# Three result gathers in flight instead of four in the combine stage of a mixture-of-experts layer

## The chip, the cores and the metric

The kernel runs on one core of a Trainium2 chip. The metric is device time in microseconds (us), taken on the device from start to end of one execution; lower is better. Engines are named as in the profile: PE (matmul), PEld (its weight loads), DVE (vector), ACT (scalar), POOL (GpSimd), SP (the queue that issues most transfers). Transfers that SP issues run in the profile's queue q1, indirect gathers and scatters that POOL issues run in q0; both share the core's 16 DMA engines.

## The reference, cut to what matters

A decoder block on 16 sequences of 128 tokens with 256 features: sparse self-attention, cross-attention, then a mixture of 64 experts, 8 of them chosen for each token. The change touches only the last step of the mixture, the weighted sum over a token's 8 expert results:

```python
topk_w, topk_idx = lax.top_k(probs, K)                 # K = 8 of E = 64
topk_w = topk_w / jnp.sum(topk_w, axis=-1, keepdims=True)
combine = zeros((T, E)).at[arange(T)[:, None], topk_idx].add(topk_w)
def body(acc, ws):
    gw, uw, dw, c = ws
    hdn = silu(x @ gw) * (x @ uw)
    return acc + c[:, None] * (hdn @ dw), None
expert_out, _ = lax.scan(body, zeros_like(x), (gate_w, up_w, down_w, combine.T))
out = expert_out + sigmoid(x @ shared_expert_gate_w) * shared_out
```

## The kernel before

The mixture is done sparsely. In the cross-attention stage POOL scatters each normalised token row to the slots of its 8 experts in a table `xs` in device memory (L1824, 128 scatters of 128 rows of 1 KB, at most `SENT_AHEAD` = 3 in flight). Then comes the **tile loop**: 192 tiles (`TILES`) of 128 rows each. SP loads tiles two at a time from `xs`, PE turns, multiplies by the expert's up weights (L2247), turns the hidden rows (L2256) and multiplies by the down weights (L2264); ACT copies and applies the gate (L2293, L2299, L2306), DVE multiplies gate and up part (L2325 `hidden_rows`) and moves the turned rows (L2331 `hidden_turned`); SP stores two finished tiles at a time (256 KB) to the table `ys`. SP waits for the tile it stores, and PE waits for both of DVE's steps in every tile.

The **combine stage** lies over the last part of the tile loop and runs on beyond it. Its unit g = 0..127 is one of 16 token blocks r = g // 8 with one of the 8 choices k = g % 8:

- POOL (`combine_pool`, L2403) issues an indirect gather: 128 rows of 1 KB from `ys` into slot g % 32 of the ring `got_rows`. POOL does nothing else in this stage. Its order is fixed in the code: gather 0 to 127.
- DVE (`combine`, L2459) multiplies the slot by the token's weight and adds it to X. While tiles remain, the combine of g is written into DVE's order after the steps of tile 97 + 5g/4 (`COMBINE_AT`), so a wait in it holds up the tile steps behind it. From g = 79 on the combines stand after the last tile. From `ADD_AT` = 104 on, eight `shared_add` operations (L2087) stand between the combines.
- SP stores the output in 8 pieces (L2173), each after the combines of two token blocks.

Three waits hold POOL in this loop: the tiles of the block must be in `ys` (semaphores `y_out0` to `y_out2`, at the first gather of each block), the ring slot must be free (`combined`, from g = 32 on: at a block's first gather, the block four before it must be combined), and gather g - `GOT_AHEAD` must have landed. The landing of gather g counts on semaphore got{g % 4}, four of them:

```python
if g >= GOT_AHEAD:
    got_until(pool, g - GOT_AHEAD)
nc.gpsimd.indirect_dma_start(
    out=got_rows[:, g % GOT_RING, :], out_offset=None, in_=ys[0:T * (E + 8 * r + 8), :],
    in_offset=bass.IndirectOffsetOnAxis(ap=slot_idx[:, r, k:k + 1], axis=0))\
    .then_inc(S(f"got{g % 4}"), 16)
```

DVE waits for a whole block at its first combine, and in the last block for each gather singly:

```python
if k == 0 and r < NS - 1:
    for last in range(8 - GOT_AHEAD, 8):
        got_until(dve, g + last)
if r == NS - 1:
    got_until(dve, g)
```

Of the kernel before, what the change touches and what calls it, by code (L numbers as in the profile page):

```python
# [42 lines left out]
HALVES, PAR = 128, 1  # L43
ROWS_AT, WEIGH_GAP, COMBINE_AT = 20, 6, 97
HIDDEN_AT, ADD_AT = 76, 104
SENT_AHEAD, GOT_AHEAD = 3, 4
CROSS_AT = 64640
XPV_AT = CROSS_AT + 88192
AGAIN = {
# [2625 lines left out]
```

## Time and profile before

| | us |
|---|---|
| median of 3 runs | 948.98 (946.95 to 949.45) |
| the profiled execution's own time | 948.45 |
| its span, from the first to the last instruction | 946.7 |
| first gather of the combine stage starts | 762.72 |
| last gather starts | 938.24 |
| last combine starts | 943.59 |

Times inside the profile count from the start of the span. In a row of the timeline, the bracket at the end tells how long the engine had been idle before the instruction and what ended that. "issue" means that nothing the profile shows was waited for. In the chain of waits, a piece named DMA runs from the start of the instruction that issued the transfer to the landing.

### The profile page before, as it was taken

The page shows a single profiled execution, that of the slowest core. Times are in us where ns is not written, and L with a number is a line of the kernel's source. Part 1 is how long each engine was busy: PE and PEld are TensorE (multiplying, and loading weights), DVE is VectorE, ACT ScalarE, POOL GpSimd, SP SyncE. Part 2 cuts the span into 40 slices and gives each one's busy share as a digit, 9 for nine tenths or more (in the row PEclk, how much of TensorE's full clock was granted, in tenths as well). Part 3 has the DMA queues.
Part 4 walks back from the last instruction along what each step waited for, and adds up shares of the span by engine and source line. Part 5 has one row for each costly group of instructions (what it writes and reads, how often), then busy time and mean ns, then how long its engine had stood idle before and what let it go on. Part 6 is the DMA issues. An engine that isn't in the chain of part 4 may idle for free.

```text
span 946.7 us, 21167 instructions
## 1 busy us (share of the span) xinstructions
PE 804.3 (85%) x6280; PEld 636.0 (67%) x6311; DVE 653.3 (69%) x1963; ACT 534.3 (56%) x1373; POOL 583.2 (62%) x768
## 2 busy tenths in 40 slices
PE   4987999999999999987787778532899999999952
PEld 3766777877777777665554554321889988899841
DVE  6856777787788887798776776550365656777776
ACT  2433676766666767565554555420567776777720
POOL 3686766576665885100665545667679656667675
PEclk9986999999999999998897999755899999999985
DMA  6210121212222111363555876643667789999955
GB/s 162 61 27 9 54 74 54 86 55 85 84 56 85 48 49 36 85 154 102 169 164 161 241 236 220 205 172 132 224 203 220 219 267 299 312 308 311 297 158 163
DMA packets 128908, 143.03 MB, mean 151 GB/s; under 512 B 25619, under 2 KB 114262, under 8 KB 128798
## 3 DMA queue, kind: packets, MB, share of 16 engines
q1 hardware_dynamic: 116510, 108.11, 37.9%
q0 software_dynamic: 12288, 33.57, 11.3%
q8 instruction: 55, 0.90, 0.4%
q14 instruction: 55, 0.45, 0.2%
HBM read 78.54 MB, written 62.93 MB: 149 GB/s over the span
## 4 chain that ended last, share of the span: by engine, by line
PE 20%; DMA 17%; DVE 10%; POOL 8%; issue 5%; ACT 0%; POOLq 0%; SPq 0%; another core or an unknown queue 0%; DVEq 0%; ACTq 0%
DMA xs<-xrow,slot_idx 8%; DMA got_rows<-ys,slot_idx 7%; PE bank L2247 5%; PE bank L2264 4%; POOL got_rows L2403 4%; POOL xs L1824 4%; DVE xmax L1514 4%; PE bank L2237 2%; PE bank L1606 2%; PE bank L1504 1%; PE bank L1581 1%; DVE X L2459 1%; DMA ys<-y_tile 1%; PE bank L2256 1%; DMA ctx_in<-xs 1%
## 5 line engine op out<-in xcount | busy, mean ns | idle before, releaser
L1824 POOL DMA_INDIRECT xs<-xrow,slot_idx x128 | 123.9, 968 | 78.0 <-DMA xs<-xrow,slot_idx 45.3
L2403 POOL DMA_INDIRECT got_rows<-ys,slot_idx x128 | 124.0, 969 | 66.4 <-issue 29.1
L947 ACT ACTIVATE probs<-bank 128x512 f32<-128x512 f32 x192 | 113.9, 604 | 85.2 <-PE bank L759 48.1
L2325 DVE TENSOR_TENSOR hid_s<-gate_s,bank 128x128 f32<-128x128 f32 x192 | 55.2, 288 | 107.5 <-ACT gate_s L2299 106.4
L2247 PE MATMUL bank<-up_res,x_turned 128*128 (+1 forms) x768 | 121.2, 281 | 1.4 <-DVE hid_s L2325 1.0
L2264 PE MATMUL bank<-down_res,hid_t 128*128 (+1 forms) x384 | 115.6, 384 | 0.1
L1681 ACT ACTIVATE probs<-bank 128x512 f32<-128x512 f32 x128 | 75.6, 611 | 66.5 <-PE bank L1581 66.0
L1514 DVE TENSOR_REDUCE xmax<-bank 128x2 f32<-128x512 f32 x128 | 85.2, 687 | 34.2 <-PE bank L1504 34.0
L2247 PEld LDWEIGHTS bank<-up_res,x_turned 128*128 128x128 f32 x768 | 103.6, 196 | 3.2 <-ACT x_turned L2293 1.3
L2293 ACT COPY x_turned<-bank 128x256 f32<-128x256 f32 x192 | 72.5, 378 | 32.6 <-PE bank L2237 32.2
L757 PE MATMUL bank<-query,keys 128*128 128x256 f32 x256 | 82.6, 346 | 0.5 <-ACT probs L947 0.4
L1070 DVE TENSOR_REDUCE blockmax<-bank 128x32 f32<-128x512 f32 x96 | 63.1, 687 | 26.7 <-PE bank L709 25.5
L1504 PE MATMUL bank<-keys_x,query_x 112*128 112x256 f32 x256 | 57.7, 312 | 27.4 <-DVE xmax L1514 27.4
L1504 PEld LDWEIGHTS bank<-keys_x,query_x 112*128 112x128 f32 x256 | 49.0, 205 | 38.2 <-DVE xmax L1514 29.9
L2306 ACT COPY y_tile<-bank 128x256 f32<-128x256 f32 x128 | 47.7, 373 | 41.9 <-PE bank L2264 39.9
L1581 PE MATMUL bank<-query_x,keys_x 114*128 114x512 f32 x128 | 64.8, 506 | 5.2 <-ACT probs L1681 4.0
L2459 DVE SCALAR_TENSOR_TENSOR X<-got_rows,left,X 128x256 f32<-128x256 f32 x128 | 61.6, 481 | 9.3 <-DMA got_rows<-ys,slot_idx 5.9
L2331 DVE TENSOR_SCALAR hid_t<-bank,par 128x128 f32<-128x128 f32 x192 | 66.3, 345 | 0.4
L1221 POOL TENSOR_TENSOR key_a<-keyT,kv_rows 64x512 bf16<-64x512 f32 x16 | 16.6, 1038 | 69.2 <-ACT keyT L900 69.2
L2264 PEld LDWEIGHTS bank<-down_res,hid_t 128*128 128x128 f32 x384 | 58.3, 192 | 0.9 <-issue 0.7
L757 PEld LDWEIGHTS bank<-query,keys 128*128 128x128 f32 x256 | 49.2, 192 | 7.9 <-ACT probs L947 0.9
L2256 PE MATMUL bank<-ident,hid_s 128*128 128x128 f32 x192 | 52.8, 275 | 0.0
(366 smaller groups left out, 2150.4 us busy)
## 6 DMA issues: line engine op xcount, KB each, us to landing
ys<-y_tile SPq DMA_DIRECT2D x64, 256.0 KB
xs<-zero_b SPq DMA_DIRECT2D x16, 512.0 KB, 3.2
ys<-xn SPq DMA_DIRECT2D x32, 256.0 KB
up_res<-in_w_up SPq DMA_DIRECT2D x6, 1280.0 KB, 8.5
keys_x<-key_rows_x SPq DMA_DIRECT2D x32, 192.0 KB
ctx_in<-in_ctx SPq DMA_DIRECT2D x32, 128.0 KB, 2.3
key_rows_x<-ctx_hi SPq DMA_DIRECT2D x256, 16.0 KB, 1.5
query_x<-xq_rows_hi SPq DMA_DIRECT2D x64, 64.0 KB
```

What stands on the lines that cost most here:

```text
L757: nc.tensor.matmul(o, keys[p][:, kvh * 4 + j, :], query[p][:, kvh, 256:512], start=True, stop=False)
L947: nc.scalar.activation(probs[:, u, :], SCORE[u % 2][:], ACT.Exp, scale=SCALE)\
L1504: last = nc.tensor.matmul(max_bank(g)[:, n * D:n * D + D], query_x[s][0:XROWS, k, pair // 2, c * 128:c * 128 + 128], keys_x[s][0:XROWS, k, ...
L1514: nc.vector.tensor_reduce(xmax[b % 2][:, m // 4, hs:hs + 2], max_bank(XH * b + m)[:].rearrange("p (h n) -> p h n", h=2), AX, ALU.max).then ...
L1581: nc.tensor.matmul(XSCORE[n % 2][:].rearrange("p (t m) -> p t m", t=2), keys_x[s][0:XROWS + 2, k, c * 128:c * 128 + 128], query_x[s][0:XRO ...
L1681: nc.scalar.activation(probs4[b % 2][:, u, :], XSCORE[n % 2][:], ACT.Exp, scale=XSCALE)\
L1824: nc.gpsimd.indirect_dma_start(out=xs, out_offset=bass.IndirectOffsetOnAxis(ap=slot_idx[:, r, k:k + 1], axis=0), in_=xrow[r % XROW_RING][: ...
L2247: last = nc.tensor.matmul(bank[2 + j % 2][:, 0:128], x_turned[j % 2][:, c * 128:c * 128 + 128], w[:, 256 * c:256 * c + 192].rearrange("p ( ...
L2264: nc.tensor.matmul(bank[6 + j % 2][:, 0:D], hid_t[j % 3][:], down_weights(j), start=True, stop=True).then_inc(S("tile_down"), 1)
L2293: nc.scalar.copy(x_turned[j % 2][:], bank[j % 2][:, 0:D]).then_inc(S("tile_kept"), 1)
L2403: nc.gpsimd.indirect_dma_start(out=got_rows[:, g % GOT_RING, :], out_offset=None, in_=ys[0:T * (E + 8 * r + 8), :], in_offset=bass.Indirec ...
L2459: nc.vector.scalar_tensor_tensor(X[:, r, :], got_rows[:, g % GOT_RING, :], weigh[:, r, k:k + 1], X[:, r, :], ALU.mult, ALU.add).then_inc(S ...
```

## The change

`GOT_AHEAD` goes from 4 to 3:

```diff
-SENT_AHEAD, GOT_AHEAD = 3, 4
+SENT_AHEAD, GOT_AHEAD = 3, 3
```

No instruction is added, removed or moved; only waits change. POOL, at the start of the combine stage (got0 to got3 are the landings of gathers 0 to 3, 4 to 7 and so on; y_out are the stores of finished tiles). Before:

```order
L2403 DMA got_rows<-ys,slot_idx 128x256 [waits y_out1,y_out2,y_out0,rows_ready]
L2403 DMA got_rows<-ys,slot_idx 128x256 x3
L2403 DMA got_rows<-ys,slot_idx 128x256 [waits got0]
L2403 DMA got_rows<-ys,slot_idx 128x256 [waits got1]
L2403 DMA got_rows<-ys,slot_idx 128x256 [waits got2]
L2403 DMA got_rows<-ys,slot_idx 128x256 [waits got3]
L2403 DMA got_rows<-ys,slot_idx 128x256 [waits y_out2,got0,y_out1,y_out0]
```

And now:

```order
L2403 DMA got_rows<-ys,slot_idx 128x256 [waits y_out1,y_out2,y_out0,rows_ready]
L2403 DMA got_rows<-ys,slot_idx 128x256 x2
L2403 DMA got_rows<-ys,slot_idx 128x256 [waits got0]
L2403 DMA got_rows<-ys,slot_idx 128x256 [waits got1]
L2403 DMA got_rows<-ys,slot_idx 128x256 [waits got2]
L2403 DMA got_rows<-ys,slot_idx 128x256 [waits got3]
L2403 DMA got_rows<-ys,slot_idx 128x256 [waits got0]
L2403 DMA got_rows<-ys,slot_idx 128x256 [waits y_out2,got1,y_out1,y_out0]
```

The fourth gather (g = 3) now waits for the first one's landing, where before the fifth did, and so on through all 128.

On DVE, at the first combine of a block, one of the waits goes (the other name in each row is the previous combine). Before:

```order
L2459 SCALAR_TENSOR_TENSOR X<-got_rows,left,X 128x256 [waits got3,got2,attn_ready,got1,got0]
```

And now:

```order
L2459 SCALAR_TENSOR_TENSOR X<-got_rows,left,X 128x256 [waits got3,attn_ready,got2,got1]
```

The landing it no longer names is that of the block's fifth gather, for which POOL has already waited before it issued the eighth.

## Rows read from the trace of the kernel before

**Rows 1.** The page: busy tenths in 40 slices, PE's granted clock, DMA engines
```profile
PE   4987999999999999987787778532899999999952
POOL 3686766576665885100665545667679656667675
PEclk9986999999999999998897999755899999999985
DMA  6210121212222111363555876643667789999955
```
**Rows 2.** The page: the chain that ended last, shares by line
```profile
DMA xs<-xrow,slot_idx 8%; DMA got_rows<-ys,slot_idx 7%; PE bank L2247 5%; PE bank L2264 4%; POOL got_rows L2403 4%; POOL xs L1824 4%; DVE xmax L1514 4%; PE bank L2237 2%; PE bank L1606 2%; PE bank L1504 1%; PE bank L1581 1%; DVE X L2459 1%; DMA ys<-y_tile 1%; PE bank L2256 1%; DMA ctx_in<-xs 1%
```
**Rows 3.** The chain in order of time, 814 to 940: start, length, what
```profile
814.50 5.13 DMA got_rows<-ys,slot_idx
819.89 5.29 DMA got_rows<-ys,slot_idx
...
838.03 6.38 DMA got_rows<-ys,slot_idx
...
876.44 4.88 DMA got_rows<-ys,slot_idx
881.58 5.63 DMA got_rows<-ys,slot_idx
...
902.55 2.64 DMA got_rows<-ys,slot_idx
...
938.24 2.65 DMA got_rows<-ys,slot_idx
```
**Rows 4.** Timeline of POOL: start, length, instruction, idle before and its end
```profile
762.72 1.07 POOL L2403 DMA_INDIRECT got_rows<-ys,slot_idx  x1 [13.92 <-DMA ys<-xn]
764.10 0.95 POOL L2403 DMA_INDIRECT got_rows<-ys,slot_idx  x1 [0.30 <-issue]
765.35 0.95 POOL L2403 DMA_INDIRECT got_rows<-ys,slot_idx  x1 [0.30 <-issue]
...
895.99 0.94 POOL L2403 DMA_INDIRECT got_rows<-ys,slot_idx  x1 [1.21 <-DMA got_rows<-ys,slot_idx]
...
927.86 0.99 POOL L2403 DMA_INDIRECT got_rows<-ys,slot_idx  x1 [0.30 <-DMA got_rows<-ys,slot_idx]
...
938.24 0.95 POOL L2403 DMA_INDIRECT got_rows<-ys,slot_idx  x1 [0.31 <-issue]
```
**Rows 5.** The gathers' line L2403 in the stretch 762 to 896: count, waits
```profile
L2403 POOL DMA_INDIRECT got_rows<-ys,slot_idx x96: 942/949/1202, 762.7 to 896.0; - x96
its engine sat idle before it (us, times) until:
  issue: 19.9, 63
  DMA got_rows<-ys,slot_idx: 17.0, 23
```
**Rows 6.** The scatters' line L1824 in the stretch 530 to 630: count, waits, landing
```profile
L1824 POOL DMA_INDIRECT xs<-xrow,slot_idx x57: 956/962/988, 530.9 to 629.5; - x57
its engine sat idle before it (us, times) until:
  DMA xs<-xrow,slot_idx: 35.0, 26
...
DMA to landing us min/median/max: 2.4/3.8/6.9
```
**Rows 7.** Busy time by stretch: engines, clock of PE, DMA share, GB/s
```profile
530.00:630.00 100.00, 68.42 (x564) 45.74 (x562) 60.13 (x249) 46.80 (x110) 55.08 (x58) 0.82 0.69 226
762.00:896.00 134.00, 133.40 (x976) 119.14 (x975) 90.63 (x296) 94.76 (x326) 91.82 (x96) 1.00 0.97 304
896.00:944.00 48.00, 22.71 (x106) 16.27 (x104) 35.89 (x79) 8.60 (x25) 32.20 (x33) 0.71 0.56 166
```
**Rows 8.** Timeline of DVE: combine 72, tile loop's end, blocks 13, 14 and 15
```profile
896.95 0.48 DVE L2459 SCALAR_TENSOR_TENSOR X<-got_rows,left,X 128x256 f32<-128x256 f32 x1
...
904.08 13.88 DVE L2459 SCALAR_TENSOR_TENSOR X<-got_rows,left,X 128x256 f32<-128x256 f32 x26
920.46 0.48 DVE L2459 SCALAR_TENSOR_TENSOR X<-got_rows,left,X 128x256 f32<-128x256 f32 x1 [2.50 <-DMA got_rows<-ys,slot_idx]
...
931.45 0.48 DVE L2459 SCALAR_TENSOR_TENSOR X<-got_rows,left,X 128x256 f32<-128x256 f32 x1 [3.42 <-DMA got_rows<-ys,slot_idx]
...
943.59 0.48 DVE L2459 SCALAR_TENSOR_TENSOR X<-got_rows,left,X 128x256 f32<-128x256 f32 x1 [0.46 <-DVE X L2459]
```
**Rows 9.** DMA queues, 808 to 850: packets, MB, share of 16 engines
```profile
q1 hardware_dynamic: 9550, 8.94, 64.8%
q0 software_dynamic: 1408, 3.85, 32.2%
```

## The prediction, made before the changed kernel was run

> **What bounds the kernel now.** I read the page first. PE is nearly full through most of the run, and from slice 31 on the DMA engines are nearly full as well, while POOL is not [rows 1]. Busy shares don't say who sets the end, so the second view is the chain that ended last: landings of `got_rows` hold 7% of the span, the gathers' own issue on POOL 4%, the combines 1% [rows 2]. So the end of the kernel hangs on the combine stage. The third view is that chain in order of time. From 814 to 887 it is a string of landings, 11 pieces of 4.88 to 6.38 us, of which group 3 shows five; later there are two short ones of 2.64 and 2.65 us [rows 3]. The reader should see that the same gather takes about twice as long while the tile loop also moves data. The stretches say the same: DMA share 0.97 and 304 GB/s up to 896, 0.56 and 166 GB/s after it; PE works 133.40 of 134 us in the first and no longer sets the pace in the second [rows 7].
>
> The fourth view is POOL's timeline. A gather that waits for nothing starts 1.25 us after the one before it: 0.95 of issue and 0.30 between [rows 4]. Gather 95 starts at 895.99, so the first 95 steps took 895.99 - 762.72 = 133.3 us, 1.403 each. The last 32 took 938.24 - 895.99 = 42.25, or 1.320 each [rows 4]. In the first stretch 23 of the 96 gathers waited for a landing, 17.0 us in all [rows 5]; taking off the 0.30 that stands before every gather leaves 10.1 us. Four in flight is already a little too few there.
>
> **Part 1: the wait on POOL.** With n in flight, gather g starts at the later of two times: 1.25 us after gather g-1, or about 0.27 us after the landing of gather g-n (814.50 + 5.13 = 819.63, next piece 819.89 [rows 3]). Nothing waits with four as long as a landing takes less than 4 x 1.25 - 0.27 = 4.73 us; with three the limit is 3 x 1.25 - 0.27 = 3.48.
>
> How long does the average crowded landing take? The trace gives it only where it was waited for. One gather in four waited, and those that the chain holds took 4.88 to 6.38; the other three in four took less than about 5; the floor is the quiet 2.65 [rows 3, 5]. My estimate for the mean is 4.6, nearer to the waited ones, since the crowd is the same for all. If it stays 4.6 with three in flight, each round of three takes 4.6 + 0.27 and the pace is 4.87 / 3 = **1.62 us** a gather instead of 1.403.
>
> The bounds. Below: a gather also queues behind its own kind. If all that a crowded landing has over the quiet one were such queueing, it would shrink with the number in flight to 3/4: 2.65 + 0.75 x 1.95 = 4.11, a pace of 4.38 / 3 = 1.46. Above: the scatters of L1824 are the same kind of transfer, 128 rows of 1 KB, and already run with three in flight. From 530 to 630 there are 57 of them with 35.0 us of waits for landings in 26 waits, at a DMA share of only 0.69 [rows 6, 7]. Less 26 x 0.30 that is 27.2 us, 0.48 each, a pace of 1.25 + 0.48 = 1.73. I take 1.62, near the middle. The scatters meet bursts that differ from the tile loop's regular ones, so their row is an end and not the value; but it shows that three in flight do not keep landings short in company.
>
> The company itself does not shrink: the tile loop's transfers are paced by PE, and they take 64.8% of the engines against 32.2% of the gathers [rows 9]. Gathers at 1.62 instead of 1.403 free about a seventh of the 32.2%, some 4% of the engines. That is why I do not keep the mean at what one sees in the waited rows, above 5.
>
> A rule of the Trainium skill speaks on this point ("DMA: Bandwidth & Descriptors", section "Queues, rings and completion order"): each DMA engine goes round between the queues with work, a packet at a time. By it a gather's packets wait for packets of the other queue whatever stands behind them in their own, so a landing would shrink little when fewer gathers are in flight, and the pace would lie between 1.62 and the upper end. No row here shows the order of packets on one engine.
>
> **The sum.** The crowd lasts until about 896, as long as the tile loop isn't touched. At 1.62 there is room for 133.3 / 1.62 = 82 gathers by then, where there were 95. The rest run in the quiet stretch, where landings of 2.65 stay under the limit of 3.48, at the 1.320 of now. Block 14's last gather is g = 119: 895.99 + 37 x 1.32 = 944.8, against 927.86 now [rows 4]. That is **+17.0 us**. As a check: 95 x (1.62 - 1.403) = 20.6 lost in the crowd, less 13 x (1.62 - 1.32) = 3.9 for the thirteen that move out of it.
>
> The quiet stretch is not quite empty: output stores of 256 KB pass through it, and some landings there will exceed 3.48. I leave that at nothing, with at most 3 us above.
>
> **Part 2: what follows on DVE.** Two things could add to or take from the 17.0.
>
> The tile loop. DVE's combine 72 starts at 896.95 and needs gathers 72 to 79 [rows 8]. At 1.62 gather 79 starts at 762.72 + 79 x 1.62 = 890.7 and lands at 895.3, 1.6 us ahead. So the tile loop is just untouched. At a pace above 1.64 the combine would wait in the middle of the tile steps, and PE with it. At 1.73 gather 79 lands at 904.0, the loop is held 7 us, and the crowd lasts to 903.
>
> The tail. After the landing of gather 119, DVE starts block 14 at 931.45 and its last combine at 943.59, 12.14 us of nearly unbroken work [rows 8]. The 8 gathers of block 15 need 8 x 1.32 = 10.6 us, less than that, so DVE still closes the kernel and the tail keeps its length. The DVE waits of 2.50 and 3.42 us before blocks 13 and 14 [rows 8] show that DVE has room and the gathers set the time of these blocks. The waits of POOL for a free ring slot can only get rarer as POOL falls behind.
>
> **Part 3: the wait that DVE loses** costs and gives nothing: the fifth gather of a block has landed before the eighth is issued, and DVE waits for the eighth.
>
> The profiled execution took 948.45 for a span of 946.7, so the new one should take 948.45 + 17.0 = 965.5. The median of before is 0.5 higher, which gives **966.0**.
>
> **The rivals.**
>
> *A. Landings shorten with the number in flight.* For it: 97% busy DMA engines are full of queued work, part of it the gathers' own. Against it: the scatters' 35.0 us of waits with three in flight. At 1.46 there are 91 gathers by 896, gather 119 starts at 895.99 + 28 x 1.32 = 933.0, +5.1: 954.
>
> *B. The tile loop is held.* Pace 1.73, the crowd to 903: 140.3 / 1.73 = 81 gathers, then 38 x 1.32 = 50.2, gather 119 at 953.2, +25.3: 974. For it: the scatters' row, and the threshold of 1.64 is only just above my value. Against it: once the loop is held its transfers thin out, and landings shorten.
>
> *C. Not slower.* The DMA engines drain the same bytes in the same time, and what waits of POOL do is choose whether a gather waits in the queue or before it. If what the tile loop leaves of the engines sets the landings, and they come at the same moments with three in flight as with four, POOL's pace stays 1.40. The place is the crowded stretch, the price is that of nothing, 949; with a little less congestion for the stores that the first gather of a block waits for, it could be 947. It decides from a mean landing of 3 x 1.403 - 0.27 = 3.94 us downward. Against it: 3.94 is less than 3/4 of the excess would leave (4.11), and PE at 133.40 of 134 us has nothing to win from freer queues [rows 7].
>
> The Trainium skill has a rule that leads to C by another way ("DMA: Bandwidth & Descriptors", section "Anatomy of one DMA — SWDGE (gpsimd) path"): a transfer takes about 2.0 us plus its bytes over 436 GB/s, so an estimate of 2.3 us for 128 KB. By it three in flight would never wait and the time would stay. The trace agrees in the quiet stretch, at 2.64 and 2.65, and disagrees in the crowded one, at 4.88 to 6.38 [rows 3]; so its chance is small, and is held in that of C.
>
> **How the numbers follow.** Forecast (pace 1.5 to 1.66, +8 to +21): 0.46. B (+21 and more): 0.20. A (+3 to +8): 0.21. C: 0.13, of which 0.10 within 0.3% and 0.03 faster. A difference of 0.3%, 2.85 us, is about what a measurement of this kernel can tell from none. So slower 0.87, same 0.10, faster 0.03. The range takes in A's 954 with a little below it, and B's 974 with 2 us for landings that are late in the quiet stretch: 952 to 976.
>
> **What would show it.** The waits of L2403 for landings grow from 17.0 us in the crowd to about 40 (82 x (1.62 - 1.25) = 30, and 0.30 more for each); a gather waits in most rounds of three rather than one in four. Gather 95 starts about 17 us later than 895.99. DVE's last combine still starts about 12.1 us after block 14's first. PE's share of the stretch to 896 stays near 133 of 134; if a DVE combine of block 8 or 9 shows a wait for `got_rows` in the tile loop, B is at work. If the pace up to 896 is under 1.46, landings have shortened and A or C holds. The forecast is wrong if the mean landing in the crowd with three in flight is not between 4.2 and 4.75.

## The result and the profile after

| | us |
|---|---|
| before, median of 10 runs beside the changed kernel | 948.86 (944.34 to 953.12) |
| three in flight, median of 10 runs | 971.32 (965.45 to 976.28) |
| ratio | 1.0236, 95% interval 1.0204 to 1.0269 |

Slower by 22.5 us, where 17.0 had been forecast. The profiled execution was a long one, 976.16 us, where nine of the ten runs took less: its span is 974.4, and the combine stage began 4.6 us later than in the one of before, at 767.29 instead of 762.72, ahead of anything that the change touches. So times of the combine stage are counted from its first gather below. From there to the end it is 974.4 - 767.3 = 207.1 us, against 946.66 - 762.72 = 183.9: some 23 us more, in line with the medians.

The page's slices, which answer to [rows 1]:

```profile
PE   5987999999999999887787787316999999998602
...
POOL 3686665776576873103665546576599355555775
PEclk9986999999999999998988888556999999999855
DMA  5200212222222120554656864726767799998535
```

In the tile loop POOL's digit is mostly 5 where it was 6 or 7, and PE's last three digits are 6, 0 and 2 where they were 9, 5 and 2: PE has nothing left to do while the gathers go on.

POOL's timeline of the changed kernel at the gathers 0 to 4, 76, 80, 119 and 127, which answers to [rows 4]:

```profile
767.29 1.07 POOL L2403 DMA_INDIRECT got_rows<-ys,slot_idx  x1 [13.92 <-DMA ys<-xn]
768.66 0.95 POOL L2403 DMA_INDIRECT got_rows<-ys,slot_idx  x1 [0.31 <-issue]
769.92 0.95 POOL L2403 DMA_INDIRECT got_rows<-ys,slot_idx  x1 [0.30 <-issue]
771.36 0.94 POOL L2403 DMA_INDIRECT got_rows<-ys,slot_idx  x1 [0.49 <-DMA got_rows<-ys,slot_idx]
772.68 0.94 POOL L2403 DMA_INDIRECT got_rows<-ys,slot_idx  x1 [0.38 <-DMA got_rows<-ys,slot_idx]
...
895.33 0.94 POOL L2403 DMA_INDIRECT got_rows<-ys,slot_idx  x1 [0.30 <-issue]
...
903.67 0.94 POOL L2403 DMA_INDIRECT got_rows<-ys,slot_idx  x1 [0.87 <-DMA got_rows<-ys,slot_idx]
...
956.23 0.94 POOL L2403 DMA_INDIRECT got_rows<-ys,slot_idx  x1 [1.18 <-DMA got_rows<-ys,slot_idx]
...
966.55 0.99 POOL L2403 DMA_INDIRECT got_rows<-ys,slot_idx  x1 [0.30 <-issue]
```

The very first gather that the change makes wait, g = 3, waits: its bracket names the landing. Its twin of before waited for nothing:

```profile
766.61 0.95 POOL L2403 DMA_INDIRECT got_rows<-ys,slot_idx  x1 [0.30 <-issue]
```

Gather 80 starts at 903.67, so the pace in company was (903.67 - 767.29) / 80 = 1.705 us; from there to gather 119 it was (956.23 - 903.67) / 39 = 1.348.

The gathers' line in the stretch 762 to 896 of the changed kernel, which answers to [rows 5], and the busy time of the same stretch, for [rows 7]:

```profile
L2403 POOL DMA_INDIRECT got_rows<-ys,slot_idx x77: 940/945/1197, 767.3 to 895.3; - x77
its engine sat idle before it (us, times) until:
  DMA got_rows<-ys,slot_idx: 36.0, 39
```

```profile
762.00:896.00 134.00, 131.53 (x966) 118.29 (x965) 88.71 (x292) 93.65 (x322) 74.16 (x77) 1.00 0.93 285
```

39 waits for landings in 77 gathers, 36.0 us, where there were 23 in 96, 17.0 us. The brackets undercount them: three of the rows that name a tile store are not the first gather of a block (one is gather 71, idle for 2.79 us), and such a gather waits for nothing but a landing. Counted by the idle time alone, 45 of the 76 gathers behind the first came more than the usual 0.30 us after the one before them, and 26 of 95 before. The DMA share went from 0.97 to 0.93. PE lost 1.9 of its 133.4 us, and the reason stands on DVE's timeline of the changed kernel (answering to [rows 8]); all rows but the last are first combines of a block, the last is the kernel's last combine:

```profile
878.58 0.53 DVE L2459 SCALAR_TENSOR_TENSOR X<-got_rows,left,X 128x256 f32<-128x256 f32 x1 [3.19 <-DMA got_rows<-ys,slot_idx]
...
891.90 0.52 DVE L2459 SCALAR_TENSOR_TENSOR X<-got_rows,left,X 128x256 f32<-128x256 f32 x1 [1.79 <-DMA got_rows<-ys,slot_idx]
...
905.57 0.48 DVE L2459 SCALAR_TENSOR_TENSOR X<-got_rows,left,X 128x256 f32<-128x256 f32 x1 [2.63 <-DMA got_rows<-ys,slot_idx]
...
936.31 4.14 DVE L2459 SCALAR_TENSOR_TENSOR X<-got_rows,left,X 128x256 f32<-128x256 f32 x8 [6.05 <-DMA got_rows<-ys,slot_idx]
...
959.16 0.48 DVE L2459 SCALAR_TENSOR_TENSOR X<-got_rows,left,X 128x256 f32<-128x256 f32 x1 [5.10 <-DMA got_rows<-ys,slot_idx]
...
971.30 0.48 DVE L2459 SCALAR_TENSOR_TENSOR X<-got_rows,left,X 128x256 f32<-128x256 f32 x1 [0.46 <-DVE X L2459]
```

The first three waits lie inside the tile loop. The first of them as PE felt it, in the timeline of the changed kernel:

```profile
879.54 0.71 PE L2247 MATMUL bank<-up_res,x_turned 128*128 x4 [1.82 <-DVE hid_s L2325]
```

So the tile loop was held a little, which is rival B's mechanism. The last two rows are the tail: from block 14's first combine to the last one 971.30 - 959.16 = 12.14 us, what it was before.

### The profile page after: what moved, and what is told of

The parts are those of the page before. It is cut to its first block, busy times and chain, and to the rows that moved or that the text cites. A ratio compares the mean times of both kernels' runs of the same rounds, so it can differ in the third digit from the quotient of the medians.

```text
span 974.4 us, 21167 instructions
## 1 busy us (share of the span) xinstructions
PE 809.4 (83%) x6280; PEld 639.4 (66%) x6311; DVE 652.0 (67%) x1963; ACT 532.9 (55%) x1373; POOL 583.8 (60%) x768
## 4 chain that ended last, share of the span: by engine, by line
PE 28%; DMA 14%; DVE 8%; POOL 7%; issue 5%; ACT 0%; DVEq 0%; another core or an unknown queue 0%; POOLq 0%; ACTq 0%; SPq 0%
DMA xs<-xrow,slot_idx 8%; PE bank L2247 8%; PE bank L2264 7%; PE bank L2237 4%; DMA got_rows<-ys,slot_idx 3%; POOL xs L1824 3%; DVE xmax L1514 3%; POOL got_rows L2403 3%; PE bank L1606 2%; PE bank L2256 2%; PE bank L1504 2%; PE bank L1581 1%; DMA ctx_in<-xs 1%; PE bank L1877 1%; DMA ys<-xn 1%
## 5 line engine op out<-in xcount | busy, mean ns | idle before, releaser
L2403 POOL DMA_INDIRECT got_rows<-ys,slot_idx x128 | 123.8, 967 | 90.4 <-DMA got_rows<-ys,slot_idx 39.3
L1824 POOL DMA_INDIRECT xs<-xrow,slot_idx x128 | 123.6, 966 | 80.0 <-DMA xs<-xrow,slot_idx 45.7
```

The source lines that it names most:

```text
L1824: nc.gpsimd.indirect_dma_start(out=xs, out_offset=bass.IndirectOffsetOnAxis(ap=slot_idx[:, r, k:k + 1], axis=0), in_=xrow[r % XROW_RING][: ...
L2403: nc.gpsimd.indirect_dma_start(out=got_rows[:, g % GOT_RING, :], out_offset=None, in_=ys[0:T * (E + 8 * r + 8), :], in_offset=bass.Indirec ...
```

## The experiments

All ran beside runs of the kernel before on the same chip, whose medians were 946.45 (the first four), 949.06 (the next four), 947.79 (three more) and 947.46 (the last). Three theories were on trial. Mine: the tile loop's transfers set how long a landing takes, the number in flight sets how many gathers share it. A: landings shrink with the number in flight. B: what costs is the held tile loop. (Rival C, no loss, fell with the result.)

A landing is not a row of the profile unless someone waited for it. For the comparison I worked its time out of the trace's records: the last of the 16 semaphore increments of a gather, less the start of its instruction (where increments are missing, the moment at which the gather behind it was let go). Each mean is from one profiled execution and depends by some 0.05 us on how the missing ones are filled in; single landings scatter by about 0.6 us around it. "Company" is the part of the stage in which the tile loop still moves data, up to 7 us before the last `hidden_turned` ends.

```
run                          in flight  gathers in company  pace  mean landing  first gather to end
before                           4            96            1.403     4.82            183.9
changed                          3            81            1.705     4.59            207.1
e1  two                          2            81            2.054     3.73            248.7
e2  six                          6            98            1.373     4.71            180.5
e3  no tile loads, three         3            96            1.378     3.38            183.3
e4  no tile loads, four          4            98            1.355     3.38            179.2
e5  three again                  3            81            1.701     4.58            207.1
e6  three only from g = 96       4            98            1.393     4.64            185.0
e7  three, combines late         3            80            1.671     4.50            204.3
e8  six, combines early          6           103            1.303     4.97            176.4
e9  four, combines early         4            97            1.383     4.67            181.6
e10 six, combines dense          6           105            1.276     4.96            170.3
e11 six, dense, adds early       6           105            1.279     4.74            170.5
e12 four, combines dense         4            97            1.385     4.68            182.1
```

### Two in flight

```diff
-SENT_AHEAD, GOT_AHEAD = 3, 3
+SENT_AHEAD, GOT_AHEAD = 3, 2
```

> GOT_AHEAD = 2. Theory (the company sets the landing, the number in flight sets how many share it): the mean landing in the crowd stays above 4 us, a gather waits in nearly every round of two, the pace is about (4.3 + 0.27) / 2 = 2.3 us while the tile loop moves data at full rate, DVE waits for blocks inside the tile loop and holds it (its end comes 20 to 40 us later), in the quiet part (2.75 + 0.27) / 2 = 1.51 a gather. Sum about 76 x 2.1 + 52 x 1.55 = 240 us from first to last gather instead of 175: about 1012 us. Rival A (landings shrink with the number in flight): 2.65 + 0.5 x 2.2 = 3.7 us, pace 2.0, about 1000. Rival C (the landings come at the same moments whatever waits before): 975 or less.

Measured: 1016.92 us, ratio 1.0745 (1.0698 to 1.0793), where my sum had 1012. The line of the gathers in the stretch 762 to 896:

```profile
L2403 POOL DMA_INDIRECT got_rows<-ys,slot_idx x64: 943/947/1241, 764.6 to 893.8; - x64
its engine sat idle before it (us, times) until:
  DMA got_rows<-ys,slot_idx: 57.2, 50
```

and its busy time:

```profile
762.00:896.00 134.00, 119.88 (x827) 107.87 (x826) 73.94 (x246) 80.48 (x276) 63.18 (x64) 0.94 0.79 241
```

The total came out near, but the mean landing was 3.73 us, where I had said above 4 and A 3.7. The second row tells why that decides nothing: PE worked only 119.88 of 134 us, since DVE held the tile loop for gathers, and the DMA share was 0.79 instead of 0.97. Number in flight and company both fell. They had to be moved apart.

### The company halved, three and four in flight

SP leaves out the tile loads after the first four pairs (in the run with four, GOT_AHEAD is 4 besides):

```diff
-            for p in range(q % BUFS, q + 1, BUFS):
-                n += 16 if 2 * p < E else 32
-            return n
+            return 16
...
             def load(p):
+                if p >= BUFS:
+                    return
                 q, buf = p % BUFS, x_tile[p % BUFS]
```

> GOT_AHEAD = 3, and SP leaves out all tile loads after the first four pairs, so the tiles compute on old rows (part of the computation is left out); half of the tile loop's traffic is gone, PE's work is the same. Theory: the DMA share in the crowd falls from 0.93 to about 0.65, the mean landing from 4.6 to about 3.3, the pace to about 1.33, and three in flight cost nearly nothing: within 3 us of its twin with four. If the number in flight alone sets the loss, the pace stays near 1.68 and the loss near 22 us. If landings fall only a little (4.0), the loss is about 8 us.

> The twin of the run before with GOT_AHEAD = 4 (the same tile loads left out, so part of the computation is missing). Theory: no waits for landings, pace 1.25 to 1.28 in the crowd until the ring is full; a mean landing like its twin's; about 945 to 948, cut off by the ring like the run with six. The pair tells the loss of three in flight in half the company.

Measured: 946.21 with three (ratio to before 1.0005, 0.9976 to 1.0034) and 940.78 with four (0.9934, 0.9907 to 0.9961). The stretch 762 to 896, with three:

```profile
762.00:896.00 134.00, 134.00 (x994) 122.06 (x992) 93.49 (x305) 95.93 (x331) 93.40 (x99) 1.00 0.68 206
```

and with four:

```profile
762.00:896.00 134.00, 134.00 (x998) 122.51 (x997) 93.41 (x305) 96.31 (x333) 94.91 (x99) 1.00 0.69 206
```

PE's work is whole and the DMA share is 0.68 and 0.69. With three in flight the mean landing fell from 4.59 us to 3.38, though the number allowed was the same: the company sets the better part of what a landing has over the quiet one.

That the run with four has 3.38 too says less about the number in flight. Mean landing over pace estimates how many gathers were really under way, and that is 3.38 / 1.378 = 2.5 with three and 3.38 / 1.355 = 2.5 with four. Landings this short seldom come up against either limit, so here the number hardly moved; the runs in full company have to tell what it does.

And 3.38 is just under the limit of 3.48 for three, so the loss of three in flight shrinks from 22.5 us to 946.21 - 940.78 = 5.4. It does not vanish, as single landings still exceed the limit. The waits of the gathers with three, 762 to 896:

```profile
  DMA got_rows<-ys,slot_idx: 14.1, 15
```

and with four:

```profile
  DVE X L2459: 7.0, 4
  DMA got_rows<-ys,slot_idx: 1.7, 2
```

I had said 3 at most. The run with four was itself stopped four times by the ring, so the two were compared once more ahead of that: gather 71 started 95.9 us after the first with three and 90.8 with four, 5.1 us apart, where in full company it was 120.5 and 99.7, 20.8 us apart. No run separates whether the tile loads delay the gathers in the DMA queues or in memory; leaving them out takes away both.

### Six in flight

```diff
-SENT_AHEAD, GOT_AHEAD = 3, 3
+SENT_AHEAD, GOT_AHEAD = 3, 6
...
-                    .then_inc(S(f"got{g % 4}"), 16)
+                    .then_inc(S(f"got{g % 8}"), 16)
...
-            engine.wait_ge(S(f"got{g % 4}"), 16 * (g // 4 + 1))
+            engine.wait_ge(S(f"got{g % 8}"), 16 * (g // 8 + 1))
```

> GOT_AHEAD = 6, with eight landing semaphores instead of four, which six in flight need. Theory: the waits of POOL for landings vanish (a landing would have to take over 7.2 us), the pace falls from 1.40 to about 1.27 in the crowd, landings stay near 4.8 us. The gain is then cut off by the ring: gather 104 needs combine 79, which stands at the end of the tile loop (904.6 before, where gather 104 started at 907.6), so 2 to 3 us are left: about 946. Rival A: landings grow to about 5.9 us (2.65 + 1.5 x 2.2) and the pace is the same 1.27. Rival C (the engines have no more to give): pace 1.40 as now, landings about 7 us, 949.

Measured: 945.61, ratio 0.9989 (0.9970 to 1.0009), not to be told from before. The mean landing was 4.71 us, not A's 5.9; but 4.71 / 1.373 = 3.4 gathers were under way, as many as before (4.82 / 1.403), so that this run decides nothing on A. Waits for landings are gone: 0.3 us in the stretch to 896, where there were 17.0. What stopped POOL instead, in its timeline (the waits over 2 us):

```profile
854.56 0.95 POOL L2403 DMA_INDIRECT got_rows<-ys,slot_idx  x1 [2.38 <-DMA ys<-y_tile]
...
866.73 0.94 POOL L2403 DMA_INDIRECT got_rows<-ys,slot_idx  x1 [2.30 <-DMA ys<-y_tile]
...
878.94 0.94 POOL L2403 DMA_INDIRECT got_rows<-ys,slot_idx  x1 [2.25 <-DMA ys<-xn]
...
891.38 0.94 POOL L2403 DMA_INDIRECT got_rows<-ys,slot_idx  x1 [2.49 <-DVE X L2459]
```

The brackets name tile stores three times, but the spacing says otherwise. It is 12.2 to 12.4 us each time, ten tiles, which is how often DVE finishes a block of combines (5 tiles for 4 gathers); a block's stores come every eight tiles. A gather at a block's start waits for both, and a row names only one. The trace's records bear that out: each of the four starts 0.86 to 0.88 us after the end of the combine that frees its slot. POOL had run into the end of the ring of 32 slots.

### Three in flight in the quiet part alone

```diff
-                    got_until(pool, g - GOT_AHEAD)
+                    got_until(pool, g - (GOT_AHEAD if g < 96 else 3))
```

(on the kernel before, with GOT_AHEAD = 4)

> Three in flight for gathers 96 to 127 only, four before. Theory: landings there are 2.7 to 3.5 us, under the limit of 3.48, so nothing but single late ones is lost: 0 to 1.5 us over before. If the wait itself cost something (a rival: each gather pays for the nearer wait, 22 us over 128 gathers is 0.17 each), 32 gathers would lose 5.5 us.

Measured: 951.20, ratio 1.0029 (1.0001 to 1.0057), 2.1 us: above my 1.5 and under 5.5, though the interval reaches from 0.1 to 5.4. That the wait itself has no price is seen better elsewhere: gathers of the changed kernel that found their landing there start 0.30 us after the end of the one before, as in the kernel before. The quiet part has company after all, the output stores, and some landings in it are late.

### The tile loop not held

```diff
-ROWS_AT, WEIGH_GAP, COMBINE_AT = 20, 6, 97
+ROWS_AT, WEIGH_GAP, COMBINE_AT = 20, 6, 109
```

(with three in flight; beside it the changed kernel once more, on the same chip)

> The changed kernel (GOT_AHEAD = 3) once more, to stand beside the next runs on one chip. Every theory: 20 to 25 us above before, the wait of POOL for landings in the crowd about 36 us.

> GOT_AHEAD = 3 and COMBINE_AT 109 instead of 97: DVE's combines stand 12 tiles later, so DVE has no reason to wait for gathers inside the tile loop. Theory (the gathers' pace in company is the loss, the held tile loop adds little): the tile loop ends about 2.8 us sooner after the first gather (141.4 as before instead of 144.2), the crowd is that much shorter, and the end moves by only 2.8 x (1 - 1.33 / 1.70) = 0.6 us: 0 to 1 us under the run with three. Rival B (the held loop carries the loss): 5 us or more come back.

Measured: three again 969.72, ratio 1.0231 (1.0202 to 1.0260); with late combines 972.85, ratio 1.0273 (1.0242 to 1.0304). The hold did go: in the profiled run PE worked 133.78 of the stretch's 134 us, and the tile loop ended 139.5 us after the first gather instead of 143.3.

```profile
762.00:896.00 134.00, 133.78 (x986) 120.70 (x985) 88.10 (x291) 95.68 (x329) 77.05 (x81) 1.00 0.94 292
```

The time did not come back: B asked for 5 us or more. Rival B as the carrier of the loss falls. Whether late combines are worth nothing or cost 2 or 3 us the overlapping intervals leave open; the profiled run of that kernel was 2.8 us shorter from first gather to end, its median 3.1 us longer.

### Both limits moved: a kernel faster than both

The run with six said that the ring is the next limit. The ring empties at DVE's pace, and that is set by COMBINE_AT. First the combines six tiles sooner, with six and with four in flight:

```diff
-ROWS_AT, WEIGH_GAP, COMBINE_AT = 20, 6, 97
+ROWS_AT, WEIGH_GAP, COMBINE_AT = 20, 6, 91
```

> GOT_AHEAD = 6 with eight landing semaphores, and COMBINE_AT 91 instead of 97: slots of the ring come free 7 us sooner, so POOL can use the pace that six in flight allow. Theory: gathers at 1.27 throughout, last gather near 924 instead of 938; then DVE closes: 44 combines of 0.52 and 8 adds of 0.79 after the tile loop's end at 904 give 933, and the end at 937: 8 to 10 us under before. If the ring was not what cut off the run with six, nothing changes from it (0 to 1 us under before). If the earlier combines wait in the tile loop, it ends later by that.

> GOT_AHEAD = 4 as before, COMBINE_AT 91 instead of 97. It splits the gain of the run with six in flight and early combines (943.0 against 949.1). Theory (both are needed: four are slowed by landings of 4.8 us to a pace of 1.40, six by the ring): 0 to 2 us under before. If the early combines alone made the gain, 6 us under before.

Measured: six 942.99, ratio 0.9932 (0.9900 to 0.9964), 6.1 us under before where I had said 8 to 10, as POOL still waited for a slot at gathers 96 and 104 (2.3 us each, not the 3.2 that the expectation of the run with six and dense combines has); four 946.48, ratio 0.9982 (0.9963 to 1.0002). Then closer together:

```diff
-                while g < 8 * NS and COMBINE_AT + 5 * g // 4 <= j:
+                while g < 8 * NS and COMBINE_AT + 9 * g // 8 <= j:
```

(COMBINE_AT = 93)

> GOT_AHEAD = 6, the combines at tile 93 + 9g/8 instead of 97 + 5g/4. With 91 + 5g/4 POOL still waited 3.2 us each at gathers 96 and 104 for a free slot; here combine 71 stands 10 tiles sooner than in before. Theory: POOL keeps 1.27 to 1.30 throughout, last gather 163 us after the first instead of 175.5, the end 173 us after the first gather instead of 184: 10 to 12 us under before. Against it: DVE is then busy 1.11 of 1.21 us in 8 of 9 tiles, and if that holds the tile loop its end moves back by some us and eats half.

> GOT_AHEAD = 4 as before, combines at tile 93 + 9g/8. It completes the square of four or six in flight with combines as before or dense. Theory: the ring no longer stops POOL, but landings of 4.8 us do, at a pace of 1.38 to 1.40 in the crowd: 2 to 4 us under before, and the rest of the 12 us of the run with six belongs to both together. If dense combines alone made the gain, 12 us under before.

Measured: six 935.83, ratio 0.9864 (0.9842 to 0.9886), 12.0 us faster than before; four 947.27, ratio 1.0012 (0.9985 to 1.0039), where I had said 2 to 4 us under. Six with the old combines gave nothing that could be told either (0.9989). Each change alone is worth at most 0.3% by its interval, both together 1.4%. The gathers' line with six and dense combines, 762 to 896:

```profile
L2403 POOL DMA_INDIRECT got_rows<-ys,slot_idx x104: 942/946/1213, 764.0 to 895.5; - x104
its engine sat idle before it (us, times) until:
  issue: 27.4, 90
...
  DVE X L2459: 0.6, 2
  DMA got_rows<-ys,slot_idx: 0.3, 1
```

104 gathers where there were 96 before and 77 with three, and 90 of them waited for nothing. PE kept 133.78 of 134 us, so the dense combines did not hold PE.

Last, the shared adds from combine 96 on:

```diff
-HIDDEN_AT, ADD_AT = 76, 104
+HIDDEN_AT, ADD_AT = 76, 96
```

> As the run before, and the eight shared adds stand from combine 96 on instead of 104, so none is left behind gather 119. Theory: from the landing of gather 119 to the end 13.2 us instead of 15.1 to 15.4, so 1.5 to 2 us under the run before, unless DVE is behind by then, in which case the order of its work changes nothing.

Measured: 934.88, ratio 0.9861 (0.9838 to 0.9884), the same as the run before it. From the landing of gather 119 to the end it took 14.9 us instead of 15.1 and not 13.2: DVE was behind the gathers by then, and in which order it does its work changes nothing.

## Why the prediction came out as it did

The time lay in the range of 952 to 976, but the range owed that to rival B, whose 974 it took in. My own band was a pace of 1.5 to 1.66 and a loss of 8 to 21 us, and both were passed, with 1.705 and 22.5. Of the signs that I had named, gather 95 came 155.9 us after the first, not about 150, and DVE's first combines of blocks 7, 8 and 9 waited in the tile loop, which was the sign for B.

**What bounds the kernel: right.** The end hangs on the gathers' pace while the tile loop moves data. Three only in the quiet part cost 2.1 us, three everywhere 22.5, and three with half the tile loop's traffic 5.4.

**The mean landing: right within its bounds.** I had estimated 4.6 us for the kernel before and let it stay with three in flight. It was 4.82 before and 4.59 after, so that the second agrees to the hundredth is luck. Over all runs in full company the means are 4.50 to 4.59 with three, 4.64 to 4.82 with four, 4.71 to 4.97 with six: about 0.1 us for each gather more that is allowed. Halving the tile loop's traffic took off 1.2 with three and 1.3 to 1.4 with four. The rule of the Trainium skill on queues that take turns ("DMA: Bandwidth & Descriptors", section "Queues, rings and completion order") fits this, in that what stands in the other queue counts for much and one's own for little; no run shows the order of packets itself. The rule of the Trainium skill of a fixed 2.0 us plus bytes over 436 GB/s ("DMA: Bandwidth & Descriptors", section "Anatomy of one DMA — SWDGE (gpsimd) path") does not: its estimate of 2.3 us for 128 KB holds roughly in the quiet stretch, where landings in the chain took 2.64 and 2.65, and is half of the 4.59 in company.

**The step that failed: from the landing to the pace.** I had written "each round of three takes 4.6 + 0.27 and the pace is 4.87 / 3 = 1.62". The landing was as put in, and the pace was 1.705. The step treats every landing as waited for, 0.27 us before the next start. But only 45 of the 76 gathers up to 896 came later than their turn; the others found their landing already there, because POOL needs 1.25 us for each issue and cannot use three that come together. The records show it: 3 x 1.705 - 4.59 = 0.53 us lie between a landing and the start it allows on average, not 0.27. (A smaller part of the 0.53 is that a block's first gather, one in eight, starts 0.77 us after the landing that holds it.) With four it is 4 x 1.403 - 4.82 = 0.79, which I could have worked out from the row of before had I asked how the formula does there: (4.82 + 0.27) / 4 = 1.27, where 1.403 was measured. A start is the later of two times, and the mean of the later one is more than what the two means give. Over the first 80 gathers it is 80 x (1.705 - 1.62) = 6.8 us, and that is all that gather 119 was late against the forecast: it started 956.23 - 767.29 = 188.9 us after the first, where the sum had 133.3 + 48.8 = 182.1 and before has 165.1. In the profiled run the loss is thus 23.8 us at gather 119 instead of 17.0.

**The quiet part: a little too short.** 1.348 instead of 1.320 is 39 x 0.028 = 1.1 us, made up for by gathers 80 to 82, for which the sum still had the slow pace; and 2.1 us of the 3 that I had set as the most for late landings were seen in the run with three there alone, give or take 3.

**The tile loop: right as a threshold, and of little weight.** I had put the point from which DVE waits in the loop at a pace of 1.64, and at 1.705 it did wait, 3.19, 1.79 and 2.63 us. The tile loop ended 144.2 us after the first gather instead of 141.4. Without the hold the median did not come back. In the profiled run gather 119 then started 186.1 us after the first instead of 189.0, so a hold's worth of at most about 3 us stays open.

**The tail: right**, 12.14 us before and after. **The lost wait of DVE**: nothing, as argued; at its first combine DVE still waits for the block's last gather.

**The rivals.** A had 3/4 of the excess over 2.65. From the 4.64 to 4.82 with four that makes 4.14 to 4.28, and the three runs with three gave 4.50 to 4.59; so A falls as priced. Something of it is left: counted by the gathers really under way, the means go from 4.56 us at 2.7 (three) over 4.70 at 3.4 (four) to 4.89 at 3.8 (six, combines early or dense), some 0.3 us a gather, an estimate, where all of the excess in proportion would be 2.05 / 3.4 = 0.6. B's mechanism was there but not its price as a carrier; its number for the pace, 1.73 from the scatters, was nearer than mine. That row held the waits as they fall and not a mean, which may be why, but its company was another (a DMA share of 0.69), so the nearness may be luck too. C asked for landings of 3.94 us or less in full company, and no run there with three or more in flight had under 4.50.

## What to carry to other kernels

When transfers are issued ahead in a fixed number, the number needed is at least the landing time under load over the issue interval, and the load is mostly the other queues' traffic; one gather fewer in flight makes the others hardly faster. Take some more, since single landings exceed the mean: with four and dense combines the mean of 4.68 was under the limit of 4.73, and the pace was still 1.385 where six had 1.276. Don't divide a mean landing by the number in flight: take a row that shows the waits with that number, or test the formula on the kernel before, where the pace is known. And a limit that seems worth nothing when lifted may only hand over to the next one: here six in flight alone gave 0.9989, closer combines alone 1.0012, both 0.9864. Last, when a limit is changed, ask whether it binds: where landings were 3.38 us, three and four allowed both meant about 2.5 under way.

## What the runs showed that I had not expected

How little one's own transfers weigh on DMA engines that are 93 to 98% busy: from three to six gathers allowed, 81 to 105 of them in company, the mean landing grew from 4.59 to 4.97 at most, while it fell to 3.38 when the other queue's loads were left out at a DMA share of 0.68. Really under way were, as an estimate from landing over pace, 4.59 / 1.705 = 2.7 with three and 4.96 / 1.276 = 3.9 with six and dense combines, so the number grew by less than the limit did; each one more cost some 0.3 us. And the busy share did not tell that the engines had more to give: with six and dense combines they moved 312 GB/s in the stretch to 896 where before it was 304, both at 0.97 to 0.98:

```profile
762.00:896.00 134.00, 133.78 (x985) 120.35 (x985) 95.61 (x311) 95.39 (x329) 99.04 (x104) 1.00 0.98 312
```
